# Rotary embedding in an attention kernel: the cosine product moves from VectorE to ScalarE and GpSimd

**Profiler page.** One profiled execution on the slowest core, in us unless ns is written; L12 is line 12 of the kernel. 1 busy time (PEld: TensorE's weight loads), 2 busy tenths in 40 slices (PEclk: granted clock), 3 DMA queues, 4 the chain that ended last, 5 costly groups with the idle time before them and its releaser, 6 DMA issues. The chain is left out here.

```text
span 2556.3 us, 45958 instructions
## 1 busy us (share of the span) xinstructions
PE 2283.0 (89%) x13826; PEld 1924.5 (75%) x13827; DVE 1777.2 (70%) x3905; ACT 1339.9 (52%) x3357; POOL 938.2 (37%) x856
## 2 busy tenths in 40 slices
PE   5989889989989988988898958789989999899997
PEld 4777777777777777777777847678878888787775
DVE  6888888888888888888889836533334444377666
ACT  4766666666666666666666623333345555423332
POOL 3444343344334334344334410366500000166563
PEclk9999999999999999999999978899999999999999
DMA  8200101010010010010100002444323333444452
GB/s 283 99 17 17 33 16 33 16 33 16 16 33 16 16 33 16 16 33 16 30 19 25 18 30 97 144 161 140 124 85 103 103 103 103 140 129 158 158 168 93
DMA packets 158371, 184.47 MB, mean 72 GB/s; under 512 B 14193, under 2 KB 143730, under 8 KB 158322
## 3 DMA queue, kind: packets, MB, share of 16 engines
q1 hardware_dynamic: 143730, 141.87, 17.4%
q0 software_dynamic: 14592, 41.96, 5.1%
HBM read 98.32 MB, written 85.46 MB: 72 GB/s over the span
## 5 line engine op out<-in xcount | busy, mean ns | idle before, releaser
L826 POOL TENSOR_TENSOR roped<-rope_c,rope_s 128x512 f32<-128x512 f32 x192 | 249.6, 1300 | 482.6 <-DVE rope_s L623 481.6
L944 PE MATMUL sh_h_ps<-sh_xT,shared_w_split 128*128 128x512 f32 x1536 | 384.0, 401 | 7.3 <-DVE sh_xT L1002 7.2
L831 POOL TENSOR_TENSOR kq<-roped,kq 128x512 fp32r<-128x512 f32 x192 | 248.5, 1294 | 284.7 <-ACT kq L454 284.7
L944 PEld LDWEIGHTS sh_h_ps<-sh_xT,shared_w_split 128*128 128x128 f32 x1536 | 288.3, 193 | 69.8 <-issue 7.4
L470 ACT ACTIVATE probs<-probs,row_inv 128x512 f32<-128x512 f32 (+3 forms) x512 | 266.8, 559 | 134.1 <-DVE row_inv L590 133.9
L305 PE MATMUL s_ps<-kq 128*128 128x512 f32 (+3 forms) x1536 | 326.2, 335 | 10.3 <-POOL kq L831 9.4
L332 PEld LDWEIGHTS o_ps<-pT,v_split 128*128 128x128 f32 x1536 | 240.3, 191 | 86.0 <-DVE pT L576 22.6
L332 PE MATMUL o_ps<-pT,v_split 128*128 128x512 f32 (+3 forms) x1536 | 275.0, 329 | 29.3 <-DVE oT L576 15.3
L461 ACT ACTIVATE probs<-s_ps,neg_max 128x512 f32<-128x512 f32 (+3 forms) x512 | 266.8, 527 | 58.6 <-DVE neg_max L582 56.5
L576 DVE TENSOR_TENSOR pT<-t_ps,pT 128x512 fp32r<-128x512 f32 (+3 forms) x512 | 231.1, 482 | 82.2 <-ACT pT L454 80.6
L454 ACT ACTIVATE pT<-t_ps 128x512 fp32r<-128x512 f32 (+3 forms) x512 | 202.3, 436 | 152.2 <-PE t_ps L318 126.1
(11 more groups left out here) (150 smaller groups left out, 4071.5 us busy)
## 6 DMA issues: line engine op xcount, KB each, us to landing
expert_rows<-filler SPq DMA_DIRECT2D x136, 128.0 KB, 1.8
e_x<-expert_rows SPq DMA_DIRECT2D x136, 128.0 KB, 2.0
expert_results<-e_y SPq DMA_DIRECT2D x136, 128.0 KB, 1.7
x_in<-_attn_hidden_states_dram SPq DMA_DIRECT2D x16, 512.0 KB, 4.1
x_res<-_attn_hidden_states_dram SPq DMA_DIRECT2D x16, 512.0 KB, 4.6
x<-yn SPq DMA_DIRECT2D x16, 512.0 KB, 3.2
xn<-wkv_in SPq DMA_DIRECT2D x16, 512.0 KB, 3.2
sh_x_in<-xn SPq DMA_DIRECT2D x16, 512.0 KB, 4.9
```

The costliest lines, as they stand in the source:

```text
L826: pool.tensor_tensor(roped[:, r, :], rope_c[:, r, :], rope_s[:, r, :], ALU.add).then_inc(rope_sum, 1)
L831: pool.tensor_tensor(kq[:, parity, j, LO, :], roped[:, r, :], kq[:, parity, j, HI, :].bitcast(F32), ALU.subtract).then_inc(kq_lo, 1)
L944: mm = pe.matmul(bank[:], w[:, a, k, m * P:(m + 1) * P], xT[:, c, k, :], start=(n == 0), stop=(n == 3 * KC - 1))
```

**Starting point.**

| what | value |
|---|---|
| time, median of 3 runs | 2563.39 us (2562.56 to 2563.97) |
| span of the profiled execution (no separate time is listed for it) | 2556.3 us |
| PE busy | 2283.0 us, 89% |
| DVE (VectorE) busy | 1777.2 us, 70% |
| ACT (ScalarE) busy | 1339.9 us, 52% |
| POOL (GpSimd) busy | 938.2 us, 37% |
| mean granted TensorE clock | 0.977 |

**Reference program.**

```python
q = (hidden_states @ Wq).reshape(b, t, NH, D).transpose(0, 2, 1, 3)
k = (hidden_states @ Wk).reshape(b, t, NKV, D).transpose(0, 2, 1, 3)
...
cos, sin = (jnp.cos(emb), jnp.sin(emb))
q = q * cos + _rotate_half(q) * sin
k = k * cos + _rotate_half(k) * sin
```

**Change tried.** ScalarE copies each projection from PSUM to an SBUF tile, GpSimd multiplies this tile in place by the cosine and then adds the sine products, and VectorE makes only the two sine products. ScalarE's copies and VectorE's sine products have new places in their lists. The core of the diff:

```diff
+            def copy_raw(pair, j, parity, unit, bank):
+                n = pair * 3 + j
+                act.wait_ge(ring_full, unit + 1)
+
+                wait_if_any(act, rope_sum, n - 1)
+                act.activation(rope_c[:, (parity * 3 + j) % 2, :], bank[:], ACT.Copy).then_inc(raw_copied, 1)
...
                     if before:
                         pT_high(pb, pp, 4)
+                    raw_next(0)
                     exponentials(b, p, 1)
                     normalise(b, p, 0)
+                    raw_next(1)
                     if before:
                         oT_high(pb, pp, 0)
                     kq_next(0)
...
                     pT_high(b, p, 1)
+                    raw_next(2)
                     exponentials(b, p, 3)
...
-            def rotate_cos(pair, j, parity, unit, bank):
+            def rotate_sin(pair, j, parity, unit, bank):
...
-                dve.wait_ge(ring_full, unit + 1)
+                half = D // 2
+
+                dve.wait_ge(raw_copied, n + 1)
 
                 wait_if_any(dve, rope_sum, n - 1)
-                dve.tensor_tensor(rope_c[:, r, :], bank[:], tables[:, t, :], ALU.mult)
...
                 dve.tensor_tensor(rope_s[0:half, r, :], bank[half:D], tables[0:half, t + 1, :], ALU.mult)
                 dve.tensor_tensor(rope_s[half:D, r, :], bank[0:half], tables[half:D, t + 1, :],
                                   ALU.mult).then_inc(ring_free, 1)
...
-                    rotate_next(0, rotate_cos)
                     row_max(b, p, 1)
                     inverse(b, p, 0)
...
-                    rotate_next(0, rotate_sin)
-                    rotate_next(1, rotate_cos)
+                    rotate_next(0)
                     inverse(b, p, 1)
...
                     row_max(b, p, 2)
-                    rotate_next(1, rotate_sin)
+                    rotate_next(1)
...
                     row_max(b, p, 3)
-                    rotate_next(2, rotate_cos)
                     pT_low(b, p, 1)
-                    rotate_next(2, rotate_sin)
+                    rotate_next(2)
                     inverse(b, p, 3)
...
             def add_products(pair, j, parity, unit):
                 n = pair * 3 + j
                 r = (parity * 3 + j) % 2
+                t = 0 if j == 0 else 2
+                pool.wait_ge(raw_copied, n + 1)
+                pool.tensor_tensor(rope_c[:, r, :], rope_c[:, r, :], tables[:, t, :], ALU.mult).then_inc(rope_cos, 1)
+                pool.wait_ge(rope_cos, n + 1)
 
                 pool.wait_ge(ring_free, unit + 1)
```

More of the change, by code:

```diff
@@ L182, in attention_phase @@
         v_hi = sem("v_hi")
+        raw_copied = sem("raw_copied")
+        rope_cos = sem("rope_cos")
         rope_sum = sem("rope_sum")
@@ L517, in kq_next, with raw_next @@
                             kq_high(b * NP + p + 1, (p + 1) % 2, j)
+                    def raw_next(j):
+                        if more:
+                            copy_raw(b * NP + p + 1, j, (p + 1) % 2, *ring_unit(b, RING_ROPE[p] + j))
                     def v_next(i):
@@ L565, in _ @@
             for j in range(3):
+                copy_raw(0, j, 0, KC + j, ring[(KC + j) % 2])
                 kq_high(0, 0, j)
@@ L624, in rotate_sin @@
                                   ALU.mult).then_inc(ring_free, 1)
-            def rotate(*which):
-                rotate_cos(*which)
-                rotate_sin(*which)
             def v_low(b, i):
@@ L717, in work, with rotate_next @@
                     pb, pp = (b, p - 1) if p else (b - 1, NP - 1)
-                    def rotate_next(j, part=rotate):
+                    def rotate_next(j):
                         if more:
-                            part(b * NP + p + 1, j, (p + 1) % 2, *ring_unit(b, RING_ROPE[p] + j))
+                            rotate_sin(b * NP + p + 1, j, (p + 1) % 2, *ring_unit(b, RING_ROPE[p] + j))
                     def v_next(i):
@@ L792, in _ @@
             dve.wait_ge(consts_loaded, 32)
-            rotate(0, 0, 0, KC, ring[KC % 2])
+            rotate_sin(0, 0, 0, KC, ring[KC % 2])
             weight_low(2, wv_s, wkv_in[:, 1])
-            rotate(0, 1, 0, KC + 1, ring[(KC + 1) % 2])
+            rotate_sin(0, 1, 0, KC + 1, ring[(KC + 1) % 2])
             weight_low(3, wo_s, wo_in[:])
-            rotate(0, 2, 0, KC + 2, ring[(KC + 2) % 2])
+            rotate_sin(0, 2, 0, KC + 2, ring[(KC + 2) % 2])
             batches(dve, work)
@@ L865, in _ @@
             inverse_std(1, mv, vare, rstd, ln_mv, ln_vare, ln_rstd)
+            pool.wait_ge(consts_loaded, 32)
             pair_work(0, 0, KC)
```

**Forecast.** The prediction took TensorE as busiest in attention (645.71 of 740 us), with its 79.6 us wait for VectorE as what could be given back. 2563.4 - 19 (earlier low part) + 8 (GpSimd's delay) = 2552 us, between 2525 and 2582 us.

**Outcome.** The kernel needs nearly the same time, 0.28% more.

The changed kernel took 2569.28 us (median of 18 runs, 2563.58 to 2578.55) against 2563.29 us for the kernel before beside it (18 runs, 2559.67 to 2566.84): ratio 1.0028, 95% interval 1.0018 to 1.0037. It is 6 us slower. The profiled execution of the changed kernel took 2572.48 us, 3 us above the median, with a span of 2570.8 us. So the two profiles lie 14.5 us apart where the medians lie 6 us apart, and totals are compared by the medians, single stretches by the profiles.

A forecast was written before the change was run, and what follows sets the result against it.

The forecast's parts named there:

- VectorE's relief: Attention pairs: without the third projection's cosine product the probabilities' low part starts about 0.3 us earlier; 19 us over 63 pairs.
- ScalarE's three copies: Per head pair, priced at 0.63 us each; the new copy delays the next exponentials by 0.6 us, with slack behind sine products.
- GpSimd makes ScalarE half a microsecond late: First head's projection: product and sum in a row end at 844.77, where ScalarE's copy began at 844.29; most pairs swallow it.
- The way to a slower kernel that the prediction named: GpSimd's longer round trip delays ScalarE in every pair, 63 times 0.5 us or 32 us: 2576 us; chance of slower 0.32.
- 8 us on all of GpSimd's delay: The forecast's whole cost term: 15 times 0.5 us in the fourth pairs of the batches, other pairs mostly swallowing the delay.
- the normalisation from SBUF to SBUF in the fourth pair: VectorE's 3.48 us normalisation runs beside GpSimd's product and sum and likely stretches by 0.5 us, 15 times: 8 us.

**Why the prediction was wrong.**

The forecast was 2552 us, faster than before; the change took 2569.28 us, 6 us slower than the 2563.29 us beside it.

The main cause, shown: on GpSimd the new cosine product stands in the second pair of each batch behind the inverse deviation of a layer norm. It makes that pair 1.66 us longer (24.18 to 25.84 us), 25 us over 15 batches, which cancels the 22 us that the other three pairs gain. Moving that one product ahead of the inverse deviation shortened the kernel by 8.9 us (2569.28 to 2560.36 us); with seven extra matmuls that kept up TensorE's clock in a wait of the third pair in both, it shortened it by 19.4 us (2566.12 to 2546.72 us), to 12.6 us under the kernel before with the same matmuls (2559.30 us). Leaving out all of GpSimd's products, with the copies kept, gave 2547.00 us where the kernel before took 2564.61 us.

*That VectorE's relief is what can be gained, some 0.3 us in each pair by an earlier low part of the probabilities, 19 us in all: the path right, the sum near by luck.* In the change the first and third pairs gain 0.33 and 0.28 us. In the third pair that the prediction read, ScalarE's wait for the row inverses fell from 1.78 to 0.98 us:

```profile
836.46 0.91 ACT L472 ACTIVATE probs<-probs,row_inv 128x384 f32<-128x384 f32 x2 [0.98 <-DVE row_inv L607]
```

With VectorE's cosine products taken out and nothing in their place this wait is 1.47 us, 0.31 us less than before, and with ScalarE's copy ahead of it 0.98 us: the copy runs inside the wait. That kernel without copies and products took 2542.26 us, 22 us under the 2564.61 us beside it. But its second pairs gain 0.92 us and not 0.3, which makes some 28 us by the lengths of the pairs, and more falls of TensorE's clock (10 third pairs against 2) took about 9 us of that back in the profiles; the prediction had neither.

*That ScalarE's three copies have slack: right.* With the copies and without GpSimd's products the kernel took 2547.00 us, 4.7 us more than without both. In the profiles of these two the first row maximum of the program comes 2.05 us later (32.59 to 34.64 us), and of the repeated pairs only the fourth is longer, by 0.25 us (22.56 to 22.81 us).

*That GpSimd makes ScalarE half a microsecond late and "in most pairs a wait swallows that": this is the step that failed.* It was read off a timeline of the third and fourth pairs, where it holds, and carried over to the second. There GpSimd waits for VectorE's statistics and then has 1.3 us of other work, both just ahead of the product. ScalarE's two waits for sums rose from 1.76 and 0.19 us to 3.02 and 1.64 us, it came to the transposed probabilities 2.0 us later, and no wait was left to swallow that. The way to a slower kernel that the prediction named, half a microsecond in every pair, had the mechanism; it takes place in one pair of four and is three times as large. The prediction put 8 us on all of GpSimd's delay; the second pairs alone cost 25 us.

*That the normalisation from SBUF to SBUF in the fourth pair stretches by half a microsecond: wrong in sign.* It fell from 3.48 to 2.61 us, and TensorE's wait behind it from 1.74 to 0.86 us. In the kernel before, GpSimd's sum and its subtraction both fall into the normalisation, which ran from 842.93 to 846.41:

```profile
842.98 1.28 POOL L826 TENSOR_TENSOR roped<-rope_c,rope_s 128x512 f32<-128x512 f32 x1 [0.78 <-DVE rope_s L623]
...
845.00 1.27 POOL L831 TENSOR_TENSOR kq<-roped,kq 128x512 fp32r<-128x512 f32 x1 [0.74 <-ACT kq L454]
...
847.22 0.63 PE L318 MATMUL t_ps<-mask_in,probs 128*128 128x128 f32 x4 [1.74 <-DVE pT L576]
```

In the changed kernel the product delays the subtraction until the normalisation is over. Its timeline in a fourth pair:

```profile
943.45 1.29 POOL L829 TENSOR_TENSOR rope_c<-rope_c,tables 128x512 f32<-128x512 f32 x1
...
944.22 2.61 DVE L703 TENSOR_SCALAR wkv_in<-yn,x_mv,x_rstd 128x256 f32<-128x256 f32 x4
...
944.96 1.40 POOL L835 TENSOR_TENSOR roped<-rope_c,rope_s 128x512 f32<-128x512 f32 x1 [0.22 <-POOL rope_c L829]
...
947.10 1.28 POOL L840 TENSOR_TENSOR kq<-roped,kq 128x512 fp32r<-128x512 f32 x1 [0.74 <-ACT kq L456]
...
947.64 0.63 PE L320 MATMUL t_ps<-mask_in,probs 128*128 128x128 f32 x4 [0.86 <-DVE pT L593]
```

The subtraction starts at 947.10, after the normalisation's end at 946.83. With the products added to the kernel before and nothing else, the fourth pair fell by 0.86 us as well; with the products left out of the change, the gain was gone but for 0.07 us.

The repeated pairs nearly balance (0.08 us a batch, 1 us over batches 1 to 14), so they do not explain why the kernel is 6 us slower and not equal. Most of that lies at the two ends of attention. At the start nothing hides GpSimd's longer chain. TensorE's first scores and, in the first batch, its second value projection, before:

```profile
32.12 1.62 PE L305 MATMUL s_ps<-kq 128*128 128x512 f32 x3 [8.10 <-POOL kq L831]
...
49.20 1.66 PE L289 MATMUL ring<-wv_split,xnT 128*128 128x512 f32 x6 [1.43 <-DVE rope_s L623]
```

and in the changed kernel:

```profile
33.42 1.62 PE L307 MATMUL s_ps<-kq 128*128 128x512 f32 x3 [9.32 <-POOL kq L840]
...
51.49 2.93 PE L291 MATMUL ring<-wv_split,xnT 128*128 128x512 f32 x6 [2.73 <-DVE rope_s L635]
```

The first wait grew by 1.22 us and the second by 1.30 us; the second projection also ran at the lower clock in this profile (2.93 us for 1.66). Taken by the row maxima of VectorE in the two profiles (a pair runs from the start of its first one to that of the next pair's), the stretch before the first pair grew by 1.3 us (33.90 to 35.21 us), the first batch by 2.7 us (81.06 to 83.77 us) and the first three pairs of the last batch by 1.2 us (63.95 to 65.11 us): there the second pair loses 1.36 us, and no rotary work of a next pair is left in the fourth for a gain. With the 1 us of the batches between, that is 6 us. In the two profiles with the wait filled the same four are 1.0, 2.0, 1.1 and 1.2 us, 5.3 us of the 6.8 us by which those medians differ. GpSimd's products are enough for the two ends: added to the kernel before, with nothing taken from VectorE, they lengthened the start by 1.3, the first batch by 3.8 and the last by 1.5 us. These are single profiles, and the first batch, where the clock also falls, varies by over 1 us from one to the next, so the shares are rough. The falls of the clock in the third pairs are not part of it: with none in either kernel the medians were 6.8 us apart all the same.

**What to carry to other kernels.**

An engine that is idle for more than half of the time can still be late: what counts is what stands just ahead of the new work in its list, pair by pair, and not the mean. When work is moved to an engine with a fixed order, put it where its input is ready and the engine is idle (here GpSimd stood idle for 7.26 us ahead of the deviation, and the product's input came 2.2 us before the idle time ended), not beside the instruction that uses its result. And read the timeline of every distinct stage of a loop before carrying a slack from one to the others.

**What the runs showed of the hardware.**

TensorE's clock took back half of an improvement: moving GpSimd's product gave 8.9 us, and 19.4 us where the clock was kept up. In every kernel without the extra matmuls TensorE waits about 2.77 us at the start of the third pair; after the same wait the granted clock fell to the lower of its two levels (1.2 instead of 2.4 GHz) in 2 of 14 third pairs of the kernel before, in 5 of the change, in 13 with the product moved and in 12 with the products left out, mostly at 0.8 to 1.2 us each. Seven extra matmuls in that wait (1.85 us, which left 1.15 us of waiting) ended it: 2560.36 us became 2546.72 us. The Trainium skill ("TensorE: Matmul & The Clock Gate", What's actually happening) says that the clock follows how busy the array has lately been; by that rule the trace agrees, as far as filling the wait ended the falls. Why the same wait is met by a fall in one kernel and seldom in another no run here shows.

VectorE's normalisation with input and output in SBUF is held up by GpSimd's work: its four parts together took 3.48 us with two GpSimd operations of 1.3 us inside, 2.61 us with one and the tail of another, and 1.37 us in the last batch, where none ran beside it. The Trainium skill ("SBUF — State Buffer", Who interferes with whom) says that such an instruction, in a mode that uses two ports, and GpSimd exclude each other for a whole instruction; the trace agrees in that the normalisation took 0.87 us less when the second operation came after its end. So more work on GpSimd can shorten it, by moving GpSimd's operations past it: with products added to GpSimd and nothing else changed it took 2.60 to 2.64 us.
